# The place of two requests in GpSimd's order: rows to add to, and the W2 chunks of a step

## What was changed

The rows of step s are asked for at the start of the step's list, right behind `slots`, and the four W2 chunks of step s itself right behind them. The other chunks of step s + 1 (0 to 7) follow as before. Before, the rows stood behind the chunks 0 to 3 of step s + 1, and the W2 chunks of step s at the end of the list of step s - 1. The wait of each W2 chunk for its buffer is the same, and so are the waits in `rows`, which now also hold back the W2 chunks.

```diff
             def next_weight(c):
                 if s + 1 < NS:
-                    if c < FT:
-                        po.wait_ge(h_pe, FT * s + c + 1)
-                    else:
-                        po.wait_ge(y_pe, 8 * s + (4 if c < FT + NYC else 8))
+                    po.wait_ge(h_pe, FT * s + c + 1)
                     weight(s + 1, c)

             if s + 4 < NS:
                 slots(s + 4)
+
+            if s:
+                rows(s)
+                for c in range(FT, NCH):
+                    po.wait_ge(y_pe, 8 * (s - 1) + (4 if c < FT + NYC else 8))
+                    weight(s, c)
             next_weight(0)
             next_weight(1)
             next_weight(2)
             next_weight(3)
-            if s:
-                rows(s)
             if s:
                 finished(s - 1, 0)
             next_weight(4)
...
-            for c in range(6, NCH):
+            for c in range(6, FT):
                 next_weight(c)
```

## The computation

```python
scores = sigmoid(x @ Wg.T) + bias             # 8 experts
_, top_k_index = top_k(scores, 2)             # two experts for each token
h1 = einsum('th,efh->tef', x, W1)             # H = 2048, FFN = 1024
h3 = einsum('th,efh->tef', x, W3)
g = silu(h1) * h3 * expert_w[:, :, None]      # zero for experts not chosen
out = einsum('tef,ehf->th', g, W2)
x = layernorm(x + out)
```

## Baseline

| | before |
|---|---|
| time, median of 3 | 2410.37 us (2382.47 to 2516.18) |
| profiled execution | 2385.53 us, span 2384.0 us |
| cores | 2345.1 to 2384.0 us |
| TensorE busy | 2047.5 us (86%) |
| matmuls of the hidden tiles, L1298 | 666.2 us |
| matmuls of the down projection, L1316 | 366.7 us |
| chain that ended last: DMA accS<-rowsH,srcU | 16% |

### Its profile

One profiled execution on the slowest core, in us unless ns is written; L12 is line 12 of the kernel. 1 busy time (PEld: TensorE's weight loads), 2 busy tenths in 40 slices (PEclk: granted clock), 3 DMA queues, 4 the chain that ended last, 5 costly groups with the idle time before them and its releaser, 6 DMA issues.

```text
span 2384.0 us, 35207 instructions; the slowest of 8 cores (2345.1 to 2384.0 us)
## 1 busy us (share of the span) xinstructions
PE 2047.5 (86%) x13326; PEld 1221.0 (51%) x13326; DVE 762.9 (32%) x2160; ACT 535.9 (22%) x689; POOL 568.7 (24%) x665
## 2 busy tenths in 40 slices
PE   4789999999999699984797887996996978969975
PEld 2234444444444244443575665664774755647743
DVE  0000142374388355554222221321221222212211
ACT  1011110110121134441132222221331322213313
POOL 2111100000000101015243332442442334424320
PEclk9899999999999899996899898998998999989988
DMA  9999744434425954436769479398496794894973
GB/s 150 147 166 169 115 69 71 71 62 72 72 36 81 187 192 159 160 134 110 169 146 189 138 151 208 115 191 157 136 196 142 169 203 155 174 201 154 202 166 138
DMA packets 98613, 340.98 MB, mean 143 GB/s; under 512 B 44176, under 2 KB 44176, under 8 KB 70032
## 3 DMA queue, kind: packets, MB, share of 16 engines
q0 software_dynamic: 84144, 247.91, 56.1%
q1 hardware_dynamic: 14304, 90.81, 10.1%
HBM read 827.62 MB, written 122.29 MB: 398 GB/s over the span
## 4 chain that ended last, share of the span: by engine, by line
PE 56%; DMA 23%; DVE 6%; issue 6%; ACT 4%; another core or an unknown queue 2%; POOL 2%; DVEq 0%; ACTq 0%; POOLq 0%
PE ps L1127 26%; PE ps L1298 17%; DMA accS<-rowsH,srcU 16%; PE ps L1316 9%; DMA xring<-xpre 3%; DMA weS<-wxT 2%; PE ps L1285 1%; PE ps L1226 1%; ACT xbS L661 1%; DVE xsS L900 1%; DMA woS<-woT 1%; ACT L664 1%; DVE accS L1057 1%; DVE xbS L927 1%
## 5 line engine op out<-in xcount | busy, mean ns | idle before, releaser
L1127 PE MATMUL ps<-xT,wring 128*128 128x512 bf16 x3072 | 689.1, 383 | 24.6 <-DMA wring<-wqT 15.1
L1298 PE MATMUL ps<-xTS,weS 128*128 128x256 bf16 x5888 | 666.2, 274 | 40.4 <-issue 25.7
L1298 PEld LDWEIGHTS ps<-xTS,weS 128*128 128x128 bf16 x5888 | 576.4, 98 | 131.8 <-issue 58.3
L1127 PEld LDWEIGHTS ps<-xT,wring 128*128 128x128 bf16 x3072 | 297.4, 99 | 391.1 <-issue 50.5
L1316 PE MATMUL ps<-weS,gTS 128*128 128x512 bf16 x1472 | 366.7, 406 | 61.9 <-DMA weS<-wxT,widU 48.1
L488 POOL DMA_INDIRECT weS<-wxT,widU x264 | 262.3, 994 | 302.6 <-PE ps L1298 105.7
L1316 PEld LDWEIGHTS ps<-weS,gTS 128*128 128x128 bf16 x1472 | 147.6, 103 | 242.2 <-issue 109.7
L1057 DVE SCALAR_TENSOR_TENSOR accS<-ps,recS,accS 128x512 f32<-128x512 f32 x184 | 134.6, 749 | 366.5 <-DMA accS<-rowsH,srcU 196.9
L1226 PE MATMUL ps<-woS,yS 128*128 128x512 bf16 x1024 | 229.4, 382 | 19.6 <-DMA woS<-woT 18.5
L1047 DVE TENSOR_TENSOR gTS<-silS,ps 128x256 bf16<-128x256 f32 x184 | 77.3, 421 | 526.9 <-ACT silS L680 494.2
L706 ACT ACTIVATE sqJ<-accS 128x2048 bf16<-128x2048 f32 x46 | 87.9, 1910 | 548.3 <-DVE accS L1057 406.9
(11 more groups left out here) (193 smaller groups left out, 1185.8 us busy)
## 6 DMA issues: line engine op xcount, KB each, us to landing
rowsH<-accS SPq DMA_DIRECT2D x46, 1024.0 KB
xring<-xpre POOLq DMA_DIRECT2D x48, 512.0 KB, 8.2
wring<-wvT POOLq DMA_DIRECT2D x32, 512.0 KB, 5.2
xsS<-xtm SPq DMA_DIRECT2D x16, 1024.0 KB, 5.1
rowsH<-xsS SPq DMA_DIRECT2D x16, 1024.0 KB, 5.8
wring<-wqT POOLq DMA_DIRECT2D x24, 512.0 KB, 5.2
weS<-wxT POOLq DMA_DIRECT2D x12, 1024.0 KB
xT<-xfm POOLq DMA_DIRECT2D x16, 512.0 KB, 35.4
```

The lines of the kernel that those rows point to most:

```text
L1127: mm = pe.matmul(out=ps[bank][:], lhsT=ring[n % NWR][:, kt * P:(kt + 1) * P], rhs=xk(c, kt), start=(kt == 0), stop=(kt == KT - 1))
L1298: mm = pe.matmul(out=ps[HB[m % 3]][:, w * SLOT:(w + 1) * SLOT], lhsT=weS[ft][:, o:o + P], rhs=xTS[:, col(kt, SLOT)], start=(kt == 0), stop ...
```

## Expected

The step loop was taken as bound by TensorE and by the DMA queue around each change of expert. 20 us outside loads plus 21 us at 7 loads, about 40 us off 2400, gave 2360 us, between 2325 and 2410.

## Measured

The changed kernel took 2460.57 us, median of 4 executions (2453.92 to 2475.8), against 2396.42 us (2379.96 to 2516.18) for the kernel before: ratio 1.03, with a 95% interval from 1.0189 to 1.0412. The profiled execution took 2455.08 us, its span is 2453.5 us. Timed again later, beside more executions of the kernel before, the ratio was 1.0124 (1.0028 to 1.0221). So the kernel became slower, by about one to three per cent; whether by more than two is open.

The account below looks back on a forecast made before the run.

Parts of the forecast that it names:

- Waits behind rows vanish, 20 us outside loads: Step loop, TensorE: of 78.5 us of waits behind rows, the 23 us outside loads mostly go, say 20 us.
- Rows asked for at the step's start fill idle DMA time: Step asking for a load's first chunks: early rows fill 4.4 us of idle DMA time, so what follows lands earlier.
- 3 us were to be won at each load: Steps around each of 7 loads: net gain taken as 3 us per load, 21 us in sum.
- W2 slips some 5 us, less the 4 gained: Loaded step, rows ahead of W2: the wait for rows vanishes, W2 lands some 5 us later, less 4 us gained.
- The way to the other side: Store before rows and W2 crawls among weight transfers: W2 10 us later at each of 7 loads, 2450 us; slower 0.09.

## Review

### Why the prediction was wrong

The forecast was 40 us faster; the kernel became slower, 2460.57 us against 2396.42. The main cause is the wait for the store of the step before, ahead of the rows, in GpSimd's one list with the weights behind it. In the changed kernel the first chunk of a new expert was asked for 13.3 to 14.8 us into its step (6.0 before). With that wait taken away (the rows then read from the residual alone, as many bytes, everything else as changed) this became 4.4 us. Both were timed on one chip beside the kernel before; on its die 0 TensorE also stops for short gaps with nothing waited for in the trace. On its other die the median core fell from 2363.5 to 2312.6 us, on die 0 the slowest core from 2465.7 to 2405.2 us. That is more than the whole change had cost there, 27 and 48 us.

- **Waits behind rows vanish, 20 us outside loads: right.** TensorE's 78.5 us behind rows are gone from the changed kernel. On cores without gaps the 14 steps between the first and the last that load nothing take 43.5 us each in it; before, such steps took up to 50.8 us, in sum 15 to 34 us more per core. With the rows moved alone, only one wait behind rows for each of the 7 loads was left.
- **Rows asked for at the step's start fill idle DMA time: the step that failed.** The rows could not be asked for at the start: they wait for a store, and the request went out only 5.8 to 7.3 us into the step. Behind it came the second request for rows, then four W2 requests that move nothing in that step, and then the load: 6 x 1.26 = 7.6 us of GpSimd. In one such step the DMA engines were busy 0.20 of the first 15 us, and 0.78 with the wait away: 0.58 x 15 = 8.7 us lost where 4.4 were to be won. Where 3 us were to be won at each load, the two steps around one took 120.2 us against 116.7 before. It was paid as waits for W1/W3: 9.1 to 36.9 us before on cores almost without gaps, 49.5 to 81.1 us after.
- **W2 slips some 5 us, less the 4 gained: the slip about right, the gain not.** Counted from the first request of the load, TensorE got the second W2 chunk after 88.1 us with the rows ahead of it and after 81.7 us with W2 moved alone (means of 7 loads on one core; 87.2 and 78.6 us on another): a slip of 6 to 9 us. But the start of the load itself, which was to gain 4 us, lost 7 to 9. That W2 was asked for 17 to 25 us into the step that needs it added nothing, as with the wait away it came 88.2 us after the load's first request. The waits for W2 rose from 48.1 to 99.8 us, and stayed at 94.6 us without the wait; even so that kernel was faster than before on the die without gaps (2312.6 against 2336.4 us), while on the other die 2405.2 against 2417.5 us is within the scatter. The Trainium skill (DMA: Bandwidth & Descriptors, SWDGE vs HWDGE vs iDMA, under "Two DMAs through the same engine are not ordered") says that descriptors of one queue on one DMA engine start in order. This agrees with those 88.1 us behind the rows, against 81.7 us ahead of them.
- **The way to the other side was named, and judged unlikely.** It said that a store crawling among weight transfers would leave the DMA engines dry, so that W2 comes 10 us later at each of 7 loads, 2450 us. The time is near, the place is not, so that it came so near is in part luck. In the steps that load, the store did crawl, landing 13.8 to 19.6 us into the step, but W2 was none the later for it. The engines ran dry in the step before, where the store landed 3.9 to 5.4 us after its issue, without crawling: late enough when the load stands behind it. This way got a chance of 0.09, although the order of the list and the store's place in it could be read beforehand.
- **The wait costs only by what stands behind it.** The wait alone, added to the order of before, cost nothing (ratio 1.0023, 0.9973 to 1.0074). W2 moved alone cost nothing on the die that is mostly without gaps (2330.9 against 2336.4 us); the rows moved alone, with the wait and two requests ahead of the load, cost 19 us there. The loss needs the wait, the requests and the load in one list.

What stays open is the die with gaps, which sets the time of the slowest core. On it W2 moved alone cost 29 us, in four executions, and no run shows why.

### What to carry to other kernels

Asking first is not asking early: what counts is when the request's own wait ends, and a list in order hands that wait to everything behind it. Before a request moves ahead of others, read what it waits for and what then stands behind it, with the time of requests that move nothing counted too. Here the load that limited the stage stood behind a wait that it didn't need itself, and taking that wait away gave 51 us back on the die without gaps.

### What the runs showed of the hardware

On one die of a chip TensorE stood still for short times between matmuls of the hidden tiles, with nothing waited for that the trace shows; on the other die of the same chip 0.2 us at most, in the changed kernel. It was die 0 in both profiles of the changed kernel and die 1 in both of the kernel before, one of which at least ran on another chip. As far as the chips are known, the die went with the chip: die 0 in all four profiles on one chip (there two cores of die 1 as well, with W2 moved alone), die 1 on two others, with the kernel before and with the wait alone added to it. Core 3 of the changed kernel (start, us, what, idle before it):

```profile
1812.73 0.27 PE L1299 MATMUL ps<-xTS,weS 128*128 128x256 bf16 x1 [0.18 <-issue]
1813.44 0.50 PE L1299 MATMUL ps<-xTS,weS 128*128 128x256 bf16 x3 [0.44 <-issue]
1814.92 0.27 PE L1299 MATMUL ps<-xTS,weS 128*128 128x256 bf16 x1 [0.98 <-issue]
1815.65 0.44 PE L1299 MATMUL ps<-xTS,weS 128*128 128x256 bf16 x2 [0.46 <-issue]
```

The granted clock through that stretch, in windows of 2 us:

```profile
1810.00:1812.00 2.00, 2.00 (x21) 1.78 (x19) 0.18 (x1) 1.64 (x1) 1.73 (x2) 1.00 1.03 156
1812.00:1814.00 2.00, 1.32 (x10) 0.66 (x8) 0.00 (x0) 0.00 (x0) 1.46 (x3) 1.00 0.93 143
...
1816.00:1818.00 2.00, 1.01 (x4) 0.23 (x3) 0.00 (x0) 0.00 (x0) 1.59 (x2) 0.50 0.98 177
...
1824.00:1826.00 2.00, 2.00 (x11) 1.44 (x10) 0.83 (x4) 0.38 (x1) 0.08 (x1) 0.50 1.05 287
```

The first gaps come at a granted clock of 1.00 (2.4 GHz), the fall to 0.50 (1.2 GHz) after them, so here the clock follows the gaps and doesn't make them. It then costs matmuls at half speed: 11 in 2 us, where 21 ran just before the gaps. The matmuls between the gaps start 0.71 to 0.73 us apart here, or twice that; what starves TensorE there no run shows. That they cost little where TensorE would have waited for rows or weights anyhow, and all of their time elsewhere, so that a change that takes waits away gains less on such a die, is an argument that no run here settles.
